# Attention block with a quantised FFN: the scales of the last four row tiles made one column operation at a time between the VectorE passes of tiles 5 to 9

## The diff under test

On GpSimd, `centre`, `last_moments` and `root` of the last four tiles each come one tile sooner (after tiles 1, 2 and 3). On VectorE, `statistics` comes before tile 2 and `furthest` after tile 3. The blocks `x_scales` and `h_scales` of these tiles are gone from behind tiles 6 and 7; `last_scale(n)` does their fifteen operations one by one, three in each of `h_scale(5)` to `h_scale(9)`, and the first waits for the root. `h_scale` has one more `settle` before its row maximum. On ScalarE, the pass of tile 1 rounds h of tile 0 before it copies the transposed x of tile 3, not after.

```diff
--- before.py
+++ after.py
@@ -62,6 +62,7 @@
 HT_SLOTS, Y_SLOTS = 4, 4
 X_BANK, DOWN_BANKS = 5, (6, 7, 4)
 TURN_STEPS = (7, 8, 9, 10, 12, 13)
+FIRST_SCALE_TILE = 5
 PAIR_OF_ONES = 1.00193786621093750
 
 
@@ -596,11 +597,11 @@
                 h_integers(t)
                 if t + XQ_SLOTS + 1 < TILES:
                     x_integers(t + XQ_SLOTS + 1)
+                if t == 1:
+                    centre(B - 1)
                 if t == 2:
-                    centre(B - 1)
+                    last_moments()
                 if t == 3:
-                    last_moments()
-                if t == 4:
                     root(slice(EARLY, TILES), 2)
 
 
@@ -768,9 +769,11 @@
             def body(t, more=True):
                 rectify(t)
                 square(t)
-                if more:
+                if more and t.c > 1:
                     xq_out(t + 2)
                 scale_h(t + -1)
+                if t.c == 1:
+                    xq_out(t + 2)
 
             max_out(At(0))
             for slot in range(SPLITS):
@@ -1317,6 +1320,44 @@
             normalise_o(At(STEPS_B - 1))
 
 
+            def last_scale(n):
+
+                at, first = slice(EARLY, TILES), slice(0, TILES - EARLY)
+                row = lambda r: ln[:, r, at]
+                ve, (sd, a, b) = row(VAR), (ln[:, r, first] for r in (ROOT, TMP0, TMP1))
+                if n == 0:
+                    dve.wait_ge(sd_c_ready, 2)
+                    dve.wait_ge(centred_read, B)
+                    steps.did(dve.reciprocal(a, sd))
+                elif n == 1:
+                    steps.did(dve.tensor_tensor(b, ve, a, ALU.mult))
+                elif n == 2:
+                    steps.did(dve.tensor_tensor(a, b, sd, ALU.add))
+                elif n == 3:
+                    steps.did(dve.reciprocal(b, a))
+                elif n == 4:
+                    steps.did(dve.tensor_scalar(row(RSTD), b, 2.0, None, ALU.mult))
+                elif n == 5:
+                    steps.did(dve.tensor_tensor(row(TMP0), x_max[:, at], row(RSTD), ALU.mult))
+                elif n == 6:
+                    steps.did(dve.tensor_scalar(row(TMP0), row(TMP0), Q_EPS, None, ALU.max))
+                elif n == 7:
+                    steps.did(dve.reciprocal(row(TMP1), row(TMP0)))
+                elif n == 8:
+                    steps.did(dve.scalar_tensor_tensor(row(XSCALE), row(TMP1), 127.0, row(RSTD), ALU.mult, ALU.mult))
+                elif n == 9:
+                    dve.scalar_tensor_tensor(row(SHIFT), row(MEAN), -1.0, row(XSCALE), ALU.mult, ALU.mult).then_inc(x_affine_ready, 1)
+                elif n == 10:
+                    steps.did(dve.scalar_tensor_tensor(row(TMP1), row(TMP0), gu_factor[:, 0:1], row(TMP0), ALU.mult, ALU.mult))
+                elif n == 11:
+                    steps.did(dve.tensor_tensor(row(HFACTOR), row(TMP1), row(TMP0), ALU.mult))
+                elif n == 12:
+                    steps.did(dve.reciprocal(row(TMP1), row(HFACTOR)))
+                elif n == 13:
+                    steps.did(dve.tensor_scalar(row(YFACTOR), row(HFACTOR), w_mean[:, 2:3], None, ALU.mult))
+                elif n == 14:
+                    steps.did(dve.tensor_scalar(row(HFLOOR), row(TMP1), Q_EPS / 127.0, None, ALU.mult))
+
             def hidden(t):
                 s = t.mod(2)
                 dve.wait_ge(relu2_ready, t.val(1, 1))
@@ -1327,13 +1368,17 @@
 
             def h_scale(t):
 
-                s = t.mod(2)
+                s, part = t.mod(2), 3 * (t.c - FIRST_SCALE_TILE)
+                last_scale(part)
                 dve.wait_ge(hid_ready, t.val(1, 1))
+                steps.settle()
                 steps.did(dve.tensor_reduce(hs[:, 0, t.c:t.c + 1], hid[:, s, :], AX_X, ALU.max, apply_absolute_value=True))
+                last_scale(part + 1)
                 if t.c >= 4:
                     result(t.c - 4)
                 steps.settle()
                 steps.did(dve.tensor_scalar(hs[:, 1, t.c:t.c + 1], hs[:, 0, t.c:t.c + 1], 1.0 / 127.0, ln[:, HFLOOR, t.c:t.c + 1], ALU.mult, ALU.max))
+                last_scale(part + 2)
                 steps.settle()
                 dve.reciprocal(hs[:, 2, t.c:t.c + 1], hs[:, 1, t.c:t.c + 1]).then_inc(h_scale_ready, 1)
 
@@ -1352,19 +1397,12 @@
             body(0)
             body(1)
             residual(At(B - 1))
-            body(2)
             dve.wait_ge(x2_ready, B)
             statistics(At(B - 1))
-            body(3)
-            body(4)
-            furthest(At(B - 1))
-            body(5)
-            body(6)
-            x_scales(slice(EARLY, TILES), 2)
-            body(7)
-            h_scales(slice(EARLY, TILES))
-            for t in range(8, TILES):
+            for t in range(2, TILES):
                 body(t)
+                if t == 3:
+                    furthest(At(B - 1))
             for t in range(TILES - 4, TILES):
                 result(t)
```

## The computation

```python
x = x + attention(layernorm(x), ctx, ctx, mask)          # 16 heads of 16
x = x + ffn(layernorm(x))

def layernorm(x):                                        # over the 256 columns
    return (x - mean(x)) / sqrt(var(x) + 1e-5)

def ffn(x):                                              # Wg, Wu: 1024 x 256; Wd: 256 x 1024
    g = bitlinear(x, Wg)
    u = bitlinear(x, Wu)
    return bitlinear(square(relu(g)) * u, Wd)

def bitlinear(x, w):
    return act_quant(x) @ weight_quant(w).T              # rows of x to integers up to 127, w to -1, 0, 1

def act_quant(x):
    scale = 127.0 / clip(max(abs(x), axis=-1), 1e-5, None)
    return clip(round(x * scale), -128.0, 127.0) / scale
```

## Baseline

| | |
|---|---|
| time, median of 3 (lowest to highest) | 269.12 us (268.97 to 270.81) |
| profiled execution: its own time, its span | 271.15 us, 269.4 us |
| busy over the span: PE, DVE, ACT, POOL | 237.8, 208.1, 177.2, 122.0 us |
| mean granted TensorE clock | 0.968 |
| granted clock in tenths, slices 31 to 40 of 40 (6.7 us each) | 9 8 9 9 5 9 9 9 9 5 |
| VectorE starts `hidden` of tiles 1 to 5 | 201.82, 206.48, 209.97, 213.71, 217.40 us |
| of tiles 6 to 10 | 220.53, 228.05, 232.10, 236.03, 239.63 us |
| of tiles 11 to 15 | 243.03, 246.51, 249.83, 253.23, 256.37 us |

### One profiled run, no edit

One profiled execution on the slowest core, in us unless ns is written; L12 is line 12 of the kernel. 1 busy time (PEld: TensorE's weight loads), 2 busy tenths in 40 slices (PEclk: granted clock), 3 DMA queues, 4 the chain that ended last, 5 costly groups with the idle time before them and its releaser, 6 DMA issues.

```text
span 269.4 us, 5450 instructions
## 1 busy us (share of the span) xinstructions
PE 237.8 (88%) x1780; PEld 145.7 (54%) x1780; DVE 208.1 (77%) x408; ACT 177.2 (66%) x293; POOL 122.0 (45%) x209
## 2 busy tenths in 40 slices
PE   7899899899699999999999999988895983998832
PEld 6555456676355756566666665654552541454421
DVE  0599987879687697887879778696568898889961
ACT  2485846002599877576876957777558997599940
POOL 9311354530201265475864322235815799467330
PEclk9999999999999999999999999999999899599995
DMA  6894868899724433333332334000001624246444
GB/s 225 271 311 147 267 167 234 250 320 298 271 64 117 121 97 93 94 99 101 103 110 75 108 88 120 1 4 2 2 0 39 61 61 117 73 104 120 117 117 136
DMA packets 61722, 34.37 MB, mean 128 GB/s; under 512 B 20848, under 2 KB 61440, under 8 KB 61696
## 3 DMA queue, kind: packets, MB, share of 16 engines
q1 hardware_dynamic: 59808, 32.73, 43.6%
q10 hardware_dynamic: 1888, 1.32, 1.5%
HBM read 21.31 MB, written 8.39 MB: 110 GB/s over the span
## 4 chain that ended last, share of the span: by engine, by line
PE 54%; DVE 13%; ACT 11%; POOL 8%; issue 8%; DMA 4%; POOLq 0%; SPq 0%; ACTq 0%
PE banks L891 9%; PE banks L904 9%; PE banks L868 8%; PE banks L829 5%; PE banks L941 5%; PE banks L1007 4%; PE banks L1038 4%; ACT k_stack L765 3%; ACT split L702 3%; POOL split L462 3%; DVE neg_max L1182 2%; PE banks L917 2%; POOL xn L587 2%; DVE rest L1140 2%; DVE q_stack L1326 2%
## 5 line engine op out<-in xcount | busy, mean ns | idle before, releaser
L702 ACT ACTIVATE split<-banks 128x512 f32<-128x512 f32 x128 | 72.5, 594 | 42.2 <-PE banks L891 41.7
L1182 DVE TENSOR_REDUCE neg_max<-banks 128x2 f32<-128x512 f32 x128 | 84.2, 685 | 18.6 <-PE banks L868 17.7
L891 PE MATMUL banks<-q_stack,k_stack 99*128 99x256 bf16 x256 | 49.1, 275 | 4.2 <-DMA q_stack<-max_parts 2.0
L868 PE MATMUL banks<-k_stack,q_stack 97*128 97x256 bf16 x256 | 49.1, 272 | 2.1 <-DVE neg_max L1182 1.5
L1007 PE MATMUL banks<-c_tr,c_in 128*128 128x512 bf16 x128 | 36.5, 413 | 9.7 <-DVE q_stack L1326 8.0
L904 PE MATMUL banks<-split,xn 128*32 128x256 f32 x512 | 34.3, 385 | 0.7 <-ACT split L702 0.7
L891 PEld LDWEIGHTS banks<-q_stack,k_stack 99*128 99x128 bf16 x256 | 19.8, 98 | 24.7 <-ACT split L702 13.9
L868 PEld LDWEIGHTS banks<-k_stack,q_stack 97*128 97x128 bf16 x256 | 24.1, 98 | 9.4 <-DVE neg_max L1182 3.7
L587 POOL TENSOR_SCALAR xn<-k_stack 128x1024 bf16<-128x1024 f32 x16 | 16.7, 1046 | 24.3 <-ACT k_stack L765 24.3
L481 POOL TENSOR_SCALAR neg_parts<-neg_max 128x16 bf16<-128x16 f32 x16 | 3.3, 205 | 49.2 <-DVE neg_max L1182 49.2
L1007 PEld LDWEIGHTS banks<-c_tr,c_in 128*128 128x128 bf16 x128 | 11.4, 104 | 24.0 <-DVE q_stack L1326 9.4
(11 more groups left out here) (136 smaller groups left out, 393.3 us busy)
## 6 DMA issues: line engine op xcount, KB each, us to landing
k_parts<-split SPq DMA_DIRECT2D x8, 384.0 KB, 3.4
k_stack<-k_parts SPq DMA_DIRECT2D x16, 192.0 KB
k_stack<-k_parts SPq DMA_DIRECT2D x48, 64.0 KB
q_parts<-split SPq DMA_DIRECT2D x8, 384.0 KB, 4.1
q_stack<-q_parts SPq DMA_DIRECT2D x16, 192.0 KB
q_stack<-q_parts SPq DMA_DIRECT2D x48, 64.0 KB
out_x<-c_in SPq DMA_DIRECT2D x16, 128.0 KB, 2.0
c_in<-in_ctx SPq DMA_DIRECT2D x3, 512.0 KB, 7.4
```

What stands on the lines that cost most here:

```text
L702: act.activation(probs[:, u, :], bank(2 + u % 2), ACT.Exp, scale=SCALE).then_inc(exp_done, 1)
L868: ins = pe.matmul(bank(max_bank(s, u))[:, k * S:(k + 1) * S], q_stack[0:K_MAX, slot, h, qt * P:(qt + 1) * P], k_stack[0:K_MAX, slot, h, :] ...
L891: ins = pe.matmul(bank(2 + u % 2)[:, k * S:(k + 1) * S], k_stack[0:K_EXP, slot, h, kt * P:(kt + 1) * P], q_stack[0:K_EXP, slot, h, :], sta ...
L1182: dve.tensor_reduce(neg_max[:, s.mod(2), u // 4, 2 * (u % 4):2 * (u % 4) + 2], bank(max_bank(s, u)).rearrange("p (k n) -> p k n", k=2), AX ...
```

## Timing with the edit

The edit saved 1.1% of the run time.

The changed kernel takes 266.12 us (265.84 to 267.16) where the kernel before, in the same comparison, takes 269.92 us (268.97 to 270.81): a ratio of 0.989 with a 95% interval of 0.985 to 0.992. (The ratios of this document are estimates for a whole comparison, not quotients of two medians; the two medians here would give 0.986.) A second comparison on another occasion gave 266.04 against 269.04 us, a ratio of 0.988 (0.985 to 0.991). By the two ratios the change is worth about 3.2 us; the medians differ by 3.8 and 3.0 us. The profiled execution took 265.84 us, 5.31 us less than that of before: 1.48 us of this lie ahead of tile 1's product (201.82 us before, 200.34 after), where no code was changed, and 3.83 us between the products of tiles 1 and 15.

The account below looks back on a forecast made before the run. It took the FFN's tile pace of about 3.4 us as set by ScalarE, VectorE and GpSimd close behind. Gain 3.1 us at tile 10, less 0.2 for half clock, is 2.9: 269.12 - 2.9 = 266.2 us, range 264.2 to 267.8.

Parts of the forecast that it names:

- The cost of the block, 5.5 us by tile 10: VectorE's ten column operations behind tile 6: steps 6 to 10 cost 5.5 us over four steps of 3.4 us.
- ScalarE's order brings 1.0 us: ScalarE's pass of tile 1: rounding tile 0 fills a 1.14 us idle, so ScalarE and GpSimd come about 1.0 us sooner.
- GpSimd sets the root's end, at 219.7 us: GpSimd's passes 1 to 3 with centring, moments and root sum to 220.7 us, less 1.0 gained: 219.7 us.
- A new wait of 2.4 us at tile 5: VectorE asks for the root behind tile 5's product, ending near 217.3 us, and stalls some 2.4 us there.
- VectorE's pace of 3.5 us with three small operations a tile: After tile 6, three small operations a tile make VectorE's pace about 3.5 us; tile 10 starts near 236.5, 3.1 us gained.
- Half clock again at tile 7, 0.2 us on average: TensorE idles some 2.5 us at tile 7 and may fall to half clock, about 0.5 us before; 0.2 taken.
- the way to a slower time: Full 2.4 us stall, columns slow as 0.97 us, TensorE at half clock over tiles 7 to 9: about 271 us; slower 0.04.

## Afterwards

### Why the prediction was right, and which of its sizes were off

The prediction said 266.2 us; the changed kernel took 266.12 and, in a second comparison, 266.04 us. Main cause of the outcome: VectorE's column work for the last four tiles stood in one piece between tiles 6 and 7, ten chained operations behind a wait for GpSimd's square root, and made a step of 7.52 us where 3.4 is usual. Now that root ends 17.7 us after VectorE's product of tile 1, not 22.5, and the operations go one by one between VectorE's passes. Three parts of about equal size bring this: ScalarE's new order in its pass of tile 1 (h of tile 0 rounded before the transposed x of tile 3 is copied; 1.0 us), centring, moments and root on GpSimd one tile sooner (1.0 us) and the spreading (1.1 us). The four steps from tile 6 to tile 10 took 19.10 us before and 13.73 us after; of the 5.37 us saved, the new wait for the root at tile 5 gives back 2.5 (that step grew from 3.13 to 5.59 us), while tile 5 itself started 0.9 us sooner: 5.4 - 2.5 + 0.9 = 3.8 us in the two profiles, where the ratios of the times show 3.2.

No part does it alone. With ScalarE's new order in all four, these ratios to the kernel before were measured:

| | columns in blocks | columns spread from tile 5 |
|---|---|---|
| root, moments, centring as late as before | 0.996 (0.994 to 0.999) | 1.003 (1.001 to 1.005) |
| one tile earlier | 0.992 (0.990 to 0.995) | 0.988 (0.985 to 0.991) |

ScalarE's order alone gives about 1.0 us, the early root 1.0 us more with the blocks kept (0.4% of 269), the spreading 1.1 us more on top of it. The first entry is the kernel before with ScalarE's order alone; it also has the statistics at their old place and no added settle, but that is worth little, as tile 3 starts 7.02 us after tile 1 there and 7.10 with them moved. With a late root the same spreading costs 1.8 us. The single steps of 0.4% are of the size of their intervals, but the product of tile 7 goes the same way: 26.2 us after tile 1's in the kernel before, 24.8 with ScalarE's order, 24.25 with the early root as well and 23.7 with the spreading on top. By tile 10 the traces show 0.98 us for the order (with the clock loss of before's profile taken out), 0.55 for the early root and 0.5 to 0.8 for the spreading, 2.1 to 2.3 us in all. The ratios show 3.2; half clock that falls in some executions of before and not in others may make up the rest, but that is not shown. The swing of 1.5% between late and early root with spread columns is well outside its intervals.

Point by point:

- **The cost of the block, 5.5 us by tile 10: right in the two profiles, too large for the usual execution.** The prediction read it from the steps of tiles 6 to 10 against four of 3.4 us. Of it, 1.04 us were the steps from tile 8 to 10, 3.93 and 3.60 us with half clock at their start; the kernel with ScalarE's order alone has the same block and made them in 3.13 and 3.36. The profiled execution of before took 271.15 us, 1.2 to 2.1 above the medians, at a mean granted clock of 0.968. Of 23 other executions of that kernel five had 0.968 and took 269.8 to 270.1 us, and nine had 0.979 or 0.980 and took 268.0 to 269.7.
- **ScalarE's order brings 1.0 us: right.** The prediction had it fill ScalarE's wait of 1.14 us. Taken out of the full change it cost 1.05 us at tile 10 against the first profile of the changed kernel and 0.8 against the second; put alone into the old kernel it gave a ratio of 0.996.
- **GpSimd sets the root's end, at 219.7 us, 17.9 us after tile 1's product: right.** It ended at 17.72 and 17.66. The sum of GpSimd's passes and added pieces held to 0.2 us since it had no wait in between.
- **A new wait of 2.4 us at tile 5: right in size, by a start that its own rows do not give.** The prediction let tile 5's product end at 217.3 us; the product's start of 217.40 less the 1.0 us of ScalarE's order, with its 1.21 us, gives 217.6. Counted from tile 1's product on the clock of the trace before, it ended at 217.8 and 216.9 in the two profiles of the changed kernel. The wait was 2.62 us in one profile; in the other 1.83 us, where half clock had made VectorE late. With the root moved ahead of the integers of x on GpSimd it fell to 1.09 us and the ratio went to 0.985, so this wait holds back part of the gain.
- **VectorE's pace of 3.5 us with three small operations a tile: a little high.** The steps were 3.43, 3.42, 3.39 and 3.49 us. The sum had tile 6 0.4 us late and each step 0.07 us long, so it put the gain at tile 10 at 3.1 us, less 0.2 for the clock; the traces show 3.8 and 3.5 us.
- **Half clock again at tile 7, 0.2 us on average: fair.** It came in one of two profiles and cost 0.3 us there. It did not stay on for three tiles at 2 us each, as the way to a slower time had it. Even in the changed kernel with the root, moments and centring put back, where TensorE waited 6.51 us and resumed at half clock, the steps behind were 3.45 and 3.82. Nor were the columns as slow as the 0.97 us of before: the longest took 0.38.

So the total agrees to 0.2 us partly by luck, because two errors met: the steps it was worked out from held 1.04 us of clock loss that other profiles with the same block lack, and the sum of what came in its place was 0.4 to 0.7 us too dear.

One explanation of mine fell. Once the result was known I put the main gain on the spreading, 2.4 us of it at tile 10; with the blocks put back and all else kept, tile 10 was only 0.5 to 0.8 us later.

### What to carry to other kernels

When work is moved from the end of a chain to an earlier place, ask when its input is ready and sum that engine's own queue up to it; here spread columns were worth 1.1 us or cost 1.8 us by nothing but how soon another engine came to the root and to the work that feeds it. A gap of 1.1 us on the engine that feeds the others is worth filling even though a wait follows, if the wait ends by the work that the gap delays: filling it here was worth about 1 us with the new wait and without it. And compare stretches between two executions only after looking at the clock of each: single steps differed by 0.8 us with the same code.

### What was seen of the hardware

**A small operation can last as long as another engine's large one.** Of the ten column operations of the block, all on 128x4 elements, eight took 0.16 to 0.31 us and two 0.80 and 0.97. The sum was 3.49 us; spread out, the same ten took 1.84 us, the longest 0.38. The two long ones end with a GpSimd operation each. In the kernel with the blocks put back they start at 220.91 and 223.69 and end at 221.88 and 224.67, while GpSimd's passes over 128x1024 elements run from 220.83 to 221.88 and from 223.61 to 224.66. Reciprocals (0.18) and the row maximum over 1024 elements (1.22) kept their length beside GpSimd's operations. Two column operations with a single SBUF tensor as input, TENSOR_SCALAR, were long as well: in the kernel before they took 0.31 and 0.26 us, spread out 0.18 and 0.16, and they ended at 226.14 and 226.63, where GpSimd operations ended at 226.12 and 226.62. The Trainium skill, "SBUF — State Buffer", section "Who interferes with whom", says that a VectorE instruction with two inputs in SBUF contends with a GpSimd one that reads SBUF, and that the later one is held until the first is done, while reduces never contend. The two long operations have two SBUF inputs and the reduce one, so this trace agrees; no run here took GpSimd's passes away to prove it.

**The granted clock differs between executions of the same code.** The same stretch around tile 3's product had a granted clock of 0.60 in the first profile of the changed kernel, and 1.00 in its second profile and in the two kernels that are the same up to there. These are the lines of the first profile and of the kernel with the blocks put back:

```profile
206.50:209.40 2.90, 2.90 (x14) 1.46 (x12) 2.80 (x5) 2.89 (x4) 2.54 (x8) 0.60 0.40 90
```
```profile
206.50:209.40 2.90, 2.90 (x21) 1.63 (x19) 2.80 (x5) 2.89 (x4) 2.54 (x8) 1.00 0.40 90
```

In the first, four matmuls went from 1.02 to 1.75 us (2.4 GHz, then for the most part 1.2). TensorE had waited 2.02 us shortly before, and 2.02 us as well in the second profile of the same kernel, which stayed at full clock. So the length of the wait alone did not settle it. The same holds at tile 7: after 2.54 us the four matmuls took 1.04 us, after 2.74 us in the other execution 1.89, and after 2.75 us in the changed kernel with ScalarE's old order 1.04 again:

```profile
223.73 1.04 PE L1008 MATMUL banks<-c_tr,c_in 128*128 128x512 bf16 x4 [2.75 <-DVE q_stack L1365]
```

It stays open what decides it.
